# Expert results transposed one chunk sooner, and the two ends of the second attention reordered

**Profiler page.** One profiled execution on the slowest core, in us unless ns is written; L12 is line 12 of the kernel. 1 busy time (PEld: TensorE's weight loads), 2 busy tenths in 40 slices (PEclk: granted clock), 3 DMA queues, 4 the chain that ended last, 5 costly groups with the idle time before them and its releaser, 6 DMA issues.

```text
span 1132.4 us, 16383 instructions
## 1 busy us (share of the span) xinstructions
PE 954.9 (84%) x4714; PEld 752.5 (66%) x4714; DVE 785.9 (69%) x2517; ACT 672.7 (59%) x1327; POOL 648.8 (57%) x606
## 2 busy tenths in 40 slices
PE   4999999998979999999951999992688726999980
PEld 3888888876767877777731888771466525877760
DVE  6777777847677777777742777774489644777765
ACT  4566656577736667676630776773478504666663
POOL 1666666643315656888875366664137772666671
PEclk9999999999989999999975999997799867999995
DMA  9970000000000000000015667653101135776627
GB/s 335 412 312 1 0 0 0 1 1 0 1 1 1 1 1 5 18 21 18 20 38 182 217 240 249 240 173 126 34 27 44 47 120 186 247 252 228 227 82 232
DMA packets 44925, 122.88 MB, mean 109 GB/s; under 512 B 8240, under 2 KB 21168, under 8 KB 38960
## 3 DMA queue, kind: packets, MB, share of 16 engines
q1 hardware_dynamic: 34864, 101.24, 24.9%
q0 software_dynamic: 9984, 20.73, 5.8%
HBM read 31.25 MB, written 42.27 MB: 65 GB/s over the span
## 4 chain that ended last, share of the span: by engine, by line
PE 50%; POOL 16%; DVE 10%; issue 10%; DMA 10%; ACT 4%; POOLq 0%; DVEq 0%; SPq 0%; ACTq 0%
PE bank L852 12%; PE bank L848 12%; PE bank L849 11%; DMA y_rows<-ysb,to_row 7%; POOL slot_rows L506 7%; POOL y_rows L539 7%; PE bank L856 4%; PE bank L913 3%; DVE lo L1921 2%; POOL rstd L449 1%; DMA y_pairs<-y_rows 1%; PE bank L1123 1%; POOL lo L474 1%; PE bank L869 1%; DVE work L1576 1%
## 5 line engine op out<-in xcount | busy, mean ns | idle before, releaser
L474 POOL TENSOR_TENSOR lo<-work,hi 128x512 fp32r<-128x512 f32 (+1 forms) x176 | 227.5, 1293 | 141.6 <-ACT hi L624 140.4
L539 POOL DMA_INDIRECT y_rows<-ysb,to_row x184 | 195.2, 1061 | 142.4 <-DVE ysb L1890 90.2
L1512 DVE TENSOR_TENSOR work<-work,bank 128x512 f32<-128x512 f32 (+1 forms) x176 | 120.0, 682 | 66.1 <-ACT work L630 63.5
L624 ACT ACTIVATE hi<-work 128x512 fp32r<-128x512 f32 (+1 forms) x176 | 110.9, 630 | 68.3 <-DVE work L1521 67.9
L506 POOL DMA_INDIRECT slot_rows<-row,pos x128 | 126.4, 988 | 36.6 <-issue 31.3
L848 PE MATMUL bank<-xh,w_high 128*128 128x512 f32 (+1 forms) x352 | 142.8, 406 | 2.3 <-ACT work L630 1.5
L852 PE MATMUL bank<-xl,w_high 128*128 128x512 f32 (+1 forms) x352 | 139.4, 396 | 0.0
L849 PE MATMUL bank<-xh,w_low 128*128 128x512 f32 (+1 forms) x352 | 139.3, 396 | 0.0
L1921 DVE TENSOR_TENSOR lo<-work,hi 128x512 fp32r<-128x512 f32 x184 | 127.0, 692 | 17.2 <-ACT hi L724 13.6
L722 ACT ACTIVATE work<-bank,staged 128x512 f32<-128x512 f32 x184 | 129.6, 706 | 6.4 <-PE bank L852 6.1
L1521 DVE TENSOR_TENSOR work<-work,bank 128x512 f32<-128x512 f32 (+1 forms) x176 | 120.5, 684 | 12.1 <-DVE work L1512 0.6
(11 more groups left out here) (234 smaller groups left out, 2244.2 us busy)
## 6 DMA issues: line engine op xcount, KB each, us to landing
staged<-experts SPq DMA_DIRECT2D x46, 1028.0 KB, 5.0
slot_rows<-row SPq DMA_DIRECT2D x1, 19008.0 KB, 51.9
xg<-slot_rows SPq DMA_DIRECT2D x46, 264.0 KB, 4.1
y_pairs<-y_rows SPq DMA_DIRECT2D x16, 512.0 KB, 5.1
experts_raw<-w_all SPq DMA_DIRECT2D x2, 2048.0 KB, 14.0
y_rows<-ysb,to_row POOLq DMA_INDIRECT x184, 2.5
w_raw<-w_all SPq DMA_DIRECT2D x4, 520.0 KB, 7.1
slot_rows<-row,pos POOLq DMA_INDIRECT x128, 2.3
```

Of the source, the lines that this page charges most:

```text
L474: nc.gpsimd.tensor_tensor(lo[0:M, n, :], work[0:M, 1, n, :], hi[0:M, n, :].bitcast(F32), ALU.subtract).then_inc(s_ul, 1)
L539: nc.gpsimd.indirect_dma_start(y_rows[:], bass.IndirectOffsetOnAxis(to_row[:, t % 4, b:b + 1], 0), ysb[:, t % 2, b, :], None).then_inc(m_s ...
L624: A(hi[0:M, n, :], work[0:M, 1, n, :], ACT.Copy).then_inc(s_uh, 1)
L1512: V.tensor_tensor(S, S, UP[(p + k) % 2][0:M, :], ALU.mult).then_inc(s_t, 1)
```

**Old kernel.**

| What | Value |
|---|---|
| time, median of 3 | 1135.46 us (1133.59 to 1138.3) |
| profiled execution, its own time | 1134.34 us |
| its span | 1132.4 us |
| TensorE busy (matmul) | 954.9 us, 84% |
| VectorE busy | 785.9 us, 69% |
| ScalarE busy | 672.7 us, 59% |
| GpSimd busy | 648.8 us, 57% |
| TensorE busy in 700 to 760 us (first expert loop) | 59.65 of 60 us, granted clock 1.00 |
| TensorE busy in 820 to 900 us (attention) | 67.18 of 80 us; VectorE 69.61 us |
| TensorE busy in 900 to 930 us (end of attention) | 13.37 of 30 us, granted clock 0.61 |

**Computes.**

```python
x = x + 0.5 * L0_ffn(layernorm(x))     # 16 small experts and a shared one, dense
x = x + L0_attn(layernorm(x))          # additive attention
x = x + 0.5 * L0_ffn(layernorm(x))
x = x + 0.5 * L1_ffn(layernorm(x))     # 8 experts, each token goes to 2
x = x + L1_attn(layernorm(x))
x = x + 0.5 * L1_ffn(layernorm(x))

def L1_attn(x):
    q, k = x @ Wq.T + bq, x @ Wk.T + bk
    attn = softmax(q @ k.T / sqrt(128)) + eye
    attn = attn - mean(attn, axis=-1)
    return attn @ x

def L1_ffn(x):
    h = gelu(x @ Wr1.T + br1)
    w, idx = top_k(softmax(h @ Wr2.T + br2), 2)
    for e in range(8):
        out += comb[:, e] * (gelu(x @ W1[e].T + b1[e]) @ W2[e].T + b2[e])
```

**Modification.** In both loops `rows_T(i - 1)` on TensorE moves from behind chunk 1 to behind chunk 0 of tile i, and `rows_out(i - 1)` on VectorE from chunk 3 to chunk 2. At the start of the attention, VectorE takes the first group's sums before it adds the second group's results, and its norm before the second group's sums. At its end, step 8 is written out by itself: TensorE applies the last group's attention weights before it transposes and ranks for the routing, and VectorE adds the last update, with the sums of the last group behind it, before it computes places.

```diff
 (TensorE, moe)
                     down(k)
                     if c == 2 and i + 2 < MOE_TILES:
                         gathered_T(i + 2)
-                    if c == 1 and i:
+                    if c == 0 and i:
                         rows_T(i - 1)
 (TensorE, attn1)
+                def step_8():
+                    q = 2 * GROUPS - 2
+                    pe.wait_ge(m_xT, q)
+                    pe.wait_ge(m_ge, q)
+                    weights_T(GROUPS - 1, 1)
+                    route_logits(q - 1, bank[5])
+                    apply(GROUPS - 1, 1)
+                    route_T(q, bank[6])
+                    route_rank(q - 1, bank[5])
+                    route_hidden(q, bank[2])
...
-                for n in range(GROUPS + 3):
+                for n in range(GROUPS):
+                    step(n)
+                step_8()
+                for n in (GROUPS + 1, GROUPS + 2):
                     step(n)
 (VectorE, attn1)
+                first = layer_norm(0, 0)
                 combine(0, 0)
+                some(first, 3)
                 combine(0, 1)
-                all_of(in_turns(layer_norm(0, 0), layer_norm(1, 1)))
-                for n in range(GROUPS + 3):
+                all_of(first)
+                all_of(layer_norm(1, 1))
+                for n in range(GROUPS):
                     step(n)
+                q = 2 * GROUPS - 2
+                all_of(in_turns(choose_steps(q - 1, bank[5]), norm_steps(q)))
+                update(GROUPS - 1, 1)
+                dve.wait_ge(s["two"], GROUPS)
+                route_head(q + 1)
+                route_place(q - 1, bank[5])
+                route_norm(q + 1)
+                route_choose(q, bank[4])
+                route_place(q, bank[4])
+                route_choose(q + 1, bank[5])
+                route_place(q + 1, bank[5])
 (VectorE, moe)
-                    if c == 3 and i:
+                    if c == 2 and i:
                         rows_out(i - 1)
```

**Outcome.** Change in run time: +0.32%.

The changed kernel takes 1140.97 us (median of 22 runs, 1136.82 to 1142.61) against 1137.53 us for the kernel before (22 runs, 1132.21 to 1140.32): a ratio of 1.0032, 95% interval 1.0022 to 1.0043, so 2.5 to 4.9 us slower. Its profiled execution took 1138.78 us with a span of 1136.8 us, 4.4 us more than the span before.

A forecast was written before the change was run, and what follows sets the result against it. The prediction took TensorE as all but saturated in the expert loops, so any wait there lengthens the kernel. Its terms, 24 - 6 - 2 - 3 - 2 = +11 us, gave 1146 us, between 1130 and 1159.

The forecast's parts named there:

- The stall: Expert loops: TensorE's moved transposes wait some 0.6 us for ScalarE's biased copy, in perhaps 40 of 44 tiles, costing 24 us.
- TensorE's waits for low parts: Expert loops: the scatter starts sooner, so these waits (1.8 us within 100 us) are mostly absorbed; 6 us back over both loops.
- The loops' ends: At each expert loop's end GpSimd's queue of scatters starts about a microsecond sooner: 2 us back.
- The attention: Start: four sums leave the chain, norm waits less, about 3 us; end: earlier last update fills GpSimd's idle 1.80 us, about 2.
- The way to the other side: Expert loops: scatters' landing sets the pace, sooner copy hides the stall, about 1124 us; faster by over 0.5% given 0.17.

**Why the forecast had the right sign and three times the size.**

The main cause of the outcome: in the two expert loops TensorE reached the transposes of the previous tile's results before ScalarE had made the biased copy that they read, in 42 of the 44 tiles in which these transposes were moved. The load of the transposes' weights stood idle for 0.60 to 0.67 us there. Each of the 40 middle tiles (20 in the middle of each loop) took 6.86 to 6.90 us, where most took about 6.45 us before, and the loops grew by 11 us; the attention gave 5.5 us back. With the loops' part alone the kernel took 10.7 us more than before; with the whole change and ScalarE's biased copy moved one place forward on ScalarE too, it took 1123.1 us, 11.4 us less than before, with middle tiles of 6.46 us. That edit changes the order on ScalarE alone, so this order is what cost.

Point by point. The forecast was +11 us: 24 us of stalls, less 6 us of TensorE's waits for low parts, 2 us at the loops' ends, 3 us at the attention's start and 2 us at its end. The timed difference was 3.4 us, and 4.4 us between the spans of the two traces.

- **The stall, forecast at 24 us (40 tiles at 0.6 us): mechanism right, size wrong.** This is the step that failed: the forecast took the idle time of the weight load, some 0.6 us until the biased copy has ended, as lost in full in every tile, and it cost 0.43 us. In the changed kernel's timeline the transposes' weight load starts at 700.07, 0.82 us behind the load in front of it, where in the kernel before it followed after 0.23 us (703.76 to 703.99): it comes 0.59 us late. But that is not lost in full: the next load starts 0.39 us behind the transposes' first (700.07 to 700.46), where before it started 0.55 us behind it (703.99 to 704.54). So 0.59 - 0.16 = 0.43 us are lost per tile; the periods of 6.89 and 6.45 us are 0.44 us apart, and 40 tiles cost 17.4 us, not 24. On the matmuls' side the wait shown is 0.21 us only. Neither idle time is the loss; the distance between the same instruction in two tiles is. The kernel before, timeline of the weight loads in front of the transposes and behind them:

```profile
703.76 0.19 PEld L852 LDWEIGHTS bank<-lo,staged 128*128 128x128 f32 x1
...
704.54 0.19 PEld L848 LDWEIGHTS bank<-xh,staged 128*128 128x128 f32 x1
```

- **That weight loads run ahead of matmuls.** The Trainium skill's page "TensorE: Matmul & The Clock Gate", section "Step-by-step: what each phase is for", says that the engine pulls weight loads in front of matmuls that are still running. The traces agree: the transposes' load shows 0.64 us of idle time where their matmuls show 0.21 us, as the load was ready to go while the matmul in front still ran.
- **TensorE's waits for low parts, forecast to give 6 us back: about right, 7 us.** Before, the 40 middle tiles took 7.0 us more than 40 times 6.45 us (131.2 and 133.9 us against 129 each), in a few tiles of 7 to 8 us; after, no tile stands out. So the middle tiles cost 17.4 - 7.0 = 10.4 us net (137.7 + 137.8 us less 131.2 + 133.9 us). Part of that relief is the stall's own: with VectorE's copy put back, so that the scatters start later, VectorE again waited 4.9 us in 100 us for landings and TensorE hardly for low parts (0.2 us in both loops).
- **The loops' ends, forecast to give 2 us: 0.9 us.** From ScalarE's last copy of gathered inputs to the load of the results it is 22.66 and 22.67 us before, 22.21 and 22.25 us after. With VectorE's copy alone put back it was 23.04 and 23.07 us, so the sooner copy makes this gain.
- **The loops' starts, for which the forecast had no term: 1.4 us.** Up to ScalarE's third copy of gathered inputs the two loops took 1.4 us more in the changed kernel's trace than before. The granted clock differs there: counted from the first transposes of gathered inputs, it was 0.50 (1.2 GHz) for 4.7 us in both loops before the change and for 7.3 and 5.6 us after it, and 1.00 (2.4 GHz) from there on. With the old loops and the new attention it stayed at 0.50 for 7.2 and 6.8 us, with the new loops and the old attention for 4.8 and 8.1 us, so the loops' part isn't what made it. Why it rose later is open.
- **The attention, forecast to give 3 + 2 us: 3.7 + 1.8 us.** At its start the first group's scores come 3.7 us sooner after the load of the results. At its end GpSimd's 1.80 us of idle time before the last group's power is gone, and no more than that came of the last update's move, since GpSimd sends rows one after the other in front of this power and behind it: VectorE's last update ran at 903.11 instead of 907.77, though the attention had begun 6.0 us later, but the power only at 910.68, behind GpSimd's queue.
- **The way to the other side**, that the landing of the scatters sets the loops' pace and the sooner copy hides the stall, held for a few tiles only: those of 7 to 8 us before. The kernel with ScalarE's copy sooner too shows what it would have been worth without the stall: the waits for low parts shrink from 10.1 us to 1.1 us, and the loops are 5.1 us shorter than before (332.1 against 337.2 us).

With the terms as measured the loops come to 10.4 (middle tiles) + 1.4 (starts) - 0.9 (ends) = +11 us (rounded), and with the attention's -5.5 us and -1.1 us in the stretches that the change doesn't touch this is the 4.4 us between the two spans. So the forecast's sum failed on the loops, +16 us in it and +11 us in the trace. The stall's size, 6.6 us too much, is most of the 7.6 us between the forecast and the timed difference; the rest is 1.0 us between trace and timing and small errors that cancel each other.

Open: with the attention's part alone the kernel took 2.4 us less (interval -4.3 to +0.1), not 5 to 6, though the attention itself was 5.9 us shorter in its trace; its loops, the old ones, took 3.7 us more there. So the two parts don't add up: alone they make +10.7 and -2.4 us, together +3.4 us. In the spans of the traces it is +11.4 and -3.0 us against +4.4 us, and nearly all of the 4.0 us between lies in the loops: 2.1 us at their starts, where the clock rose at other times, and 1.9 us in the middle tiles, mostly waits for low parts (12.1 us with the attention's part alone, 10.1 us before) that the whole change no longer has. How much the starts and these waits vary by themselves was not measured.

**What to carry to other kernels.**

Moving a consumer forward on an engine that is full gained here only when its producer followed: look in the trace for the producer's end, lay it beside the time at which the consumer would now stand, and look at what the producer's engine does just before; here one change of place on ScalarE turned +0.3% into -0.9%. A wait between two engines that also wait for each other elsewhere comes back in every round, so price it by the change of the loop's period. That a loop takes the same time in every round doesn't tell what sets its pace: the stalled tiles were even (6.86 to 6.90 us, TensorE busy 97%), and so were those without the stall (6.41 to 6.49 us, TensorE busy 100%). Look at what the engine waits for before calling it saturated.

**What the runs showed of the hardware that was not expected.**

The busy share hardly tells a stalled loop from a full one. The stretch of 700 to 760 us of the changed kernel (us, PE busy, PEld busy, DVE, ACT, POOL, granted clock, DMA share, GB/s):

```profile
700.00:760.00 60.00, 58.21 (x281) 45.74 (x282) 43.48 (x96) 40.83 (x70) 35.27 (x36) 1.00 0.68 233
```

and of the kernel with ScalarE's copy sooner:

```profile
700.00:760.00 60.00, 60.00 (x301) 49.17 (x299) 46.13 (x103) 44.00 (x77) 36.67 (x38) 1.00 0.62 215
```

TensorE is 97% and 100% busy, 3 points apart, but 281 and 301 matmuls ran, 7% apart. The number of instructions, at the same granted clock of 1.00, shows the difference that the busy time of the matmuls blurs; the busy time of the weight loads, 45.74 and 49.17 us, shows it too.

A scatter of 64 KB landed after 2.2 us at the least, 2.5 us in the median and 6.6 us at the most in the kernel before. The Trainium skill's page "DMA: Bandwidth & Descriptors", section "Anatomy of one DMA", gives a fit of 2.0 us plus the bytes over 436 GB/s, an estimate of 2.15 us here: the quickest landings agree, the median is 0.35 us above it and the longest 4.4 us. The chain that ended last shows what a long one did to a tile of 7.95 us in the kernel before (start us, us, what):

```profile
1036.19 6.01 DMA y_rows<-ysb,to_row
...
1042.43 0.70 DVE lo L1921
...
1043.17 0.50 PE bank L852
```

VectorE's low part stood behind the row numbers for a later tile's scatter, whose buffer is free only when an earlier scatter has landed, and TensorE stood behind the low part.
